# State-space scan beside a mixture-of-experts stage: the product with C on GpSimd, the product with B into PSUM, chunks of two states

### What does this kernel compute?

```python
# state-space block (B=4, L=512 steps, 512 channels, 16 states)
def step(state, inp):
    d, b, c, u = inp
    dA = jnp.exp(d[..., None] * A)
    state = state * dA + (d * u)[..., None] * b[:, None, :]
    y = jnp.einsum('bdn,bn->bd', state, c)
    return (state, y)
...
y = y + D[None, :, None] * x
# experts (x: 2048 x 512, F = 2048, two experts chosen)
h = jax.nn.gelu(jnp.einsum('nd,kdf->knf', x, w1s) + b1s[:, None, :])
y = jnp.einsum('knf,kfd->knd', h, w2s) + b2s[:, None, :]
out = jnp.einsum('nk,knd->nd', rw, y)
```

### What was edited?

In the expert stage the scan works in eight chunks of two states in place of four of four. VectorE's product with B goes into a PSUM bank, which the scan reads. The product with C runs on GpSimd, in place, once VectorE has come to the scan of the next chunk (`port_left`). In chunks 4, 5 and 6 of a unit GpSimd also adds the two products, and TensorE turns one tile of 512 steps in place of two. Four decay buffers and three state buffers share one region. The up product uses two PSUM banks in place of four. The additions of b2 are spread over the units, two in each.

```diff
+ND1, NH1 = 4, 3
...
+    h0 = v(sc, 4096, NH * NS * L, "p (s n t) -> p s n t", s=NH, n=NS)
+    st = v(sc, 4096, 2 * TT * L, "p (s n t) -> p s n t", s=2, n=TT)
...
+    dA1 = v(sc, 0, ND1 * NS * L, "p (s n t) -> p s n t", s=ND1, n=NS)
+    b2b = v(sc, ND1 * NS * L, 2 * L, "p (s t) -> p s t", s=2)
+    h1 = v(sc, (ND1 + 1) * NS * L, NH1 * NS * L, "p (s n t) -> p s n t", s=NH1, n=NS)
...
+    BANK_DOWN, BANK_Y, BANK_BX = 2, 5, 6
+    bx1 = v(ps, 512 * BANK_BX, NS * L, "p (n t) -> p n t", n=NS)
+    PAIRED, SUM_LAG = (4, 5, 6), 2
...
-            pe.wait_ge(p_ready[c % 2], m // 2 + 1 + CR_TWO)
-            for n in range(CH):
+            pe.wait_ge(c1_done, m + 1)
+            for n in range(1 if c in PAIRED else NS):
                 for t in range(TT):
-                    last = mm(bank[7][:, t * P:t * P + P], st[:, c % 2, n, t * P:t * P + P], ident[:, :],
+                    last = mm(bk[:, t * P:t * P + P], h1[:, m % NH1, n, t * P:t * P + P], ident[:, :],
                               is_transpose=True, start=False, stop=True, skip_group_check=True)
-            last.then_inc(st_free[c % 2], 1)
+            last.then_inc(sum1_done, 1)
+        def sums_after(p):
+            if p % 2 and p // 2 - SUM_LAG + NCH * w >= 0:
+                sum_chunk(p // 2 - SUM_LAG + NCH * w)
...
+                            n = FT * g + f
+                            pe.wait_ge(h_full, 8 * w + n - 2 + 1 + CR_HID)
                             for kd in range(KD):
-                                last = mm3(bank[f][:, :], [w1g[:, a, kd, f * P:f * P + P] for a in range(2)],
+                                last = mm3(bank[n % 2][:, :], [w1g[:, a, kd, f * P:f * P + P] for a in range(2)],
                                            [xT[:, a, kd, g * L:g * L + L] for a in range(2)], kd == 0, kd == KD - 1)
                             last.then_inc(up_done, 1)
-                            if g == 0 and f == 1 and w:
-                                sum_chunk(4 * w - 1)
-                            if g == 1 and f == 2:
-                                sum_chunk(4 * w)
+                            sums_after(n)
...
-                                last = mm3(bank[4 + n % 3][:, :], [hT[:, a, g, f, t * P:t * P + P] for a in range(2)],
+                                last = mm3(bank[BANK_DOWN + n % 3][:, :], [hT[:, a, g, f, t * P:t * P + P] for a in range(2)],
                                            [w2g[:, a, f, :] for a in range(2)], f == 0, f == FT - 1)
                             last.then_inc(down_done, 1)
-                            if n == 1:
-                                sum_chunk(4 * w + 1)
-                            if n == 6:
-                                sum_chunk(4 * w + 2)
-        sum_chunk(NC * NB * ET - 1)
+                            sums_after(2 * FT + n)
+        for m in range(STEPS - SUM_LAG, STEPS):
+            sum_chunk(m)
...
+        def exps(m):
+            u, c = m // NCH, m % NCH
             if c == 0:
-                act.wait_ge(pt_in1[et % 2], 16 * (2 * b + et // 2) + 16)
-            act.wait_ge(dA_free[s], m + CR_ONE)
-            exp4(s, pt[:, et % 2, 1, 1:], 1, et, c).then_inc(dA_ready[s], 1)
+                act.wait_ge(pt_in1[u % 2], 16 * (u // 2) + 16)
+            if m >= ND1:
+                act.wait_ge(scan1_done, m - ND1 + 1)
+            for n in range(NS):
+                last = A(dA1[:, m % ND1, n, 1:], pt[:, u % 2, 1, 1:], ACT.Exp, scale=negA[1][:, u % ET, NS * c + n:NS * c + n + 1])
+            last.then_inc(dA1_done, 1)
...
+        act.wait_ge(dA1_zero, 1)
+        for c in range(ND1):
+            exps(c)
         for j in range(NB):
             for k in range(NG):
                 w = 4 * j + k
-                exps(j, k, 0)
-                exps(j, k, 1)
                 split_hi(w2_in, 16 * w + 16, w2g[:, 0], stage, down_done, 8 * w + CR_DOWN, w2_hi)
                 if k == 0:
                     act.wait_ge(b1_in, 16 * j + 16)
-                    act.wait_ge(b2_used, j + 1 + CR_ONE)
                 for g in range(2):
                     for f in range(FT):
                         gelu(w, k, g, f)
                         if g == 0 and f == FT - 1 and w:
                             copy_y(w - 1)
                 split_hi(w1_in, 16 * w + 32, w1g[:, 0], stage, up_done, 8 * w + 8 + CR_UP, w1_hi)
-                exps(j, k, 2)
-                exps(j, k, 3)
+                for c in range(NCH * w + ND1, min(NCH * w + ND1 + NCH, STEPS)):
+                    exps(c)
...
-        def scan(b, et, c):
-            s, m = c % 2, 8 * b + 2 * et + c // 2
-            dve.wait_ge(dA_ready[s], m + 1)
-            dve.wait_ge(bx_ready[s], m + 1)
-            V.tensor_tensor_scan(flat(st[:, s]), flat(dA[:, s]), flat(st[:, s]), 0.0, ALU.mult, ALU.add).then_inc(dA_free[s], 1)
-        def times_c(b, et, c):
-            s, m = c % 2, 8 * b + 2 * et + c // 2
-            dve.wait_ge(dA_free[s], m + 1 + CR_ONE)
-            V.tensor_tensor(st[:, s], st[:, s], bc[:, 1, CH * c:CH * c + CH, :], ALU.mult).then_inc(p_ready[s], 1)
-        def b_times(b, et, c):
-            s, m = c % 2, 8 * b + 2 * et + c // 2
+        def b_times(m):
+            u, c = m // NCH, m % NCH
             if c == 0:
-                dve.wait_ge(q1_ready, ET * b + et + 1)
-            if et == 0:
-                dve.wait_ge(bc_in[c], 32 * b + 32)
-            dve.wait_ge(st_free[s], m + CR_ST)
-            V.tensor_tensor(st[:, s], pt[:, et % 2, 2:3, :].to_broadcast([P, CH, L]), bc[:, 0, CH * c:CH * c + CH, :],
-                            ALU.mult).then_inc(bx_ready[s], 1)
+                dve.wait_ge(q1_ready, u + 1)
+            if u % ET == 0:
+                dve.wait_ge(bc_in[c // 2], 32 * (u // ET) + 32)
+            if m:
+                dve.wait_ge(scan1_done, m)
+            V.tensor_tensor(bx1, pt[:, u % 2, 2:3, :].to_broadcast([P, NS, L]), bc[:, 0, NS * c:NS * c + NS, :], ALU.mult).then_inc(bx1_done, 1)
+        def scan(m):
+            dve.wait_ge(dA1_done, m + 1)
+            dve.wait_ge(bx1_done, m + 1)
+            if m >= NH1:
+                dve.wait_ge(sum1_done, m - NH1 + 1)
+            V.tensor_tensor_scan(flat(h1[:, m % NH1]), flat(dA1[:, m % ND1]), flat(bx1), 0.0, ALU.mult, ALU.add).then_inc(scan1_done, 1)
...
+                def add_b2(w, t):
+                    dve.wait_ge(b2_in, 16 * j + 16)
+                    dve.wait_ge(evac_done, 8 * w + CR_EV)
+                    xt = x_sb[:, HTILES * (1 - hf) + t, :]
+                    V.scalar_tensor_tensor(out=xt, in0=b2b[:, i], scalar=cf(t, cbias), in1=xt, op0=ALU.mult, op1=ALU.add).then_inc(b2_used, 1)
                 if j == 0:
                     dve.wait_ge(x_back, 32)
-                dve.wait_ge(b2_in, 16 * j + 16)
-                dve.wait_ge(evac_done, 32 * j + CR_EV)
-                for t in range(HTILES):
-                    xt = x_sb[:, HTILES * (1 - hf) + t, :]
-                    ins = V.scalar_tensor_tensor(out=xt, in0=b2b, scalar=cf(t, cbias), in1=xt, op0=ALU.mult, op1=ALU.add)
-                ins.then_inc(b2_used, 1)
-                dve.wait_ge(b2_used, j + 1 + CR_ONE)
                 for k in range(NG):
                     w = 4 * j + k
-                    b_times(j, k, 0)
-                    scan(j, k, 0)
-                    lo_hidden(w, 0, 0)
-                    times_c(j, k, 0)
-                    lo_hidden(w, 0, 1)
-                    lo_weights(w2_hi, w + 1, w2g, w2_lo)
-                    lo_hidden(w, 0, 2)
-                    b_times(j, k, 1)
-                    lo_hidden(w, 0, 3)
-                    scan(j, k, 1)
-                    lo_hidden(w, 1, 0)
-                    times_c(j, k, 1)
-                    lo_hidden(w, 1, 1)
-                    lo_hidden(w, 1, 2)
-                    lo_hidden(w, 1, 3)
-                    evac(w, 0)
-                    lo_weights(w1_hi, w + 2, w1g, w1_lo)
-                    evac(w, 1)
-                    b_times(j, k, 2)
-                    evac(w, 2)
-                    scan(j, k, 2)
-                    evac(w, 3)
-                    times_c(j, k, 2)
-                    evac(w, 4)
-                    b_times(j, k, 3)
-                    evac(w, 5)
-                    scan(j, k, 3)
-                    evac(w, 6)
-                    times_c(j, k, 3)
-                    evac(w, 7)
+                    for c in range(NCH):
+                        m = NCH * w + c
+                        b_times(m)
+                        if c < FT:
+                            if c == 0:
+                                lo_weights(w2_hi, w + 1, w2g, w2_lo)
+                            for f in ((2 * c - 1, 2 * c) if c else (0,)):
+                                lo_hidden(w, f // FT, f % FT)
+                            if c in (1, 3):
+                                add_b2(w, 2 * k + c // 2)
+                        if c == FT:
+                            dve.wait_ge(b2_used, 2 * w + 2)
+                            lo_hidden(w, 1, FT - 1)
```

(135 more changed lines are left out.)

### What does the profiler show before the change?

One profiled execution on the slowest core, in us unless ns is written; L12 is line 12 of the kernel. 1 busy time (PEld: TensorE's weight loads), 2 busy tenths in 40 slices (PEclk: granted clock), 3 DMA queues, 4 the chain that ended last, 5 costly groups with the idle time before them and its releaser, 6 DMA issues.

```text
span 2129.1 us, 26428 instructions
## 1 busy us (share of the span) xinstructions
PE 1910.1 (90%) x10514; PEld 1147.9 (54%) x10514; DVE 1551.5 (73%) x1321; ACT 1054.3 (50%) x1428; POOL 504.0 (24%) x222
## 2 busy tenths in 40 slices
PE   3998997998887699989998999999946999999999
PEld 1777776777686355545554555455523444444444
DVE  3777866866865799999999999999975545433333
ACT  3786686685774355545554555455523223312222
POOL 1689578468583000010000000100000000000000
PEclk8999998999997799999999999999967999999999
DMA  4113214214112811151125111511122111121111
GB/s 162 63 48 133 86 43 159 93 36 151 61 36 65 330 55 55 56 217 55 55 97 215 55 55 50 222 55 55 45 84 79 60 42 38 59 99 60 60 59 39
DMA packets 92574, 185.69 MB, mean 87 GB/s; under 512 B 10994, under 2 KB 27634, under 8 KB 88370
## 3 DMA queue, kind: packets, MB, share of 16 engines
q1 hardware_dynamic: 92466, 184.20, 24.8%
HBM read 152.32 MB, written 31.85 MB: 87 GB/s over the span
## 4 chain that ended last, share of the span: by engine, by line
PE 39%; DVE 39%; issue 7%; ACT 7%; POOL 5%; DMA 2%; SPq 1%; DVEq 0%; ACTq 0%; POOLq 0%
PE ps L755 25%; DVE st L1494 12%; DVE st L1509 6%; DVE st L1500 6%; PE ps L650 5%; DVE st L1343 3%; POOL st L1686 3%; DVE pool L1528 2%; PE ps L670 2%; DVE x_sb L1536 2%; DVE pool L1515 2%; PE ps L576 1%; ACT pool L1173 1%; POOL bc L1677 1%; ACT dA L1023 1%
## 5 line engine op out<-in xcount | busy, mean ns | idle before, releaser
L755 PE MATMUL ps<-pool 128*128 128x512 f16 x3840 | 849.5, 380 | 47.5 <-DVE x_sb L1536 21.9
L755 PEld LDWEIGHTS ps<-pool 128*128 128x128 f16 x3840 | 374.6, 98 | 495.0 <-DVE x_sb L1536 31.1
L1686 POOL TENSOR_TENSOR st<-st,bc 128x1024 f32<-128x1024 f32 x128 | 315.9, 2472 | 173.2 <-DVE st L1343 172.8
L1343 DVE TENSOR_TENSOR_SCAN st<-dA,ps 128x1024 f32<-128x1024 f32 x128 | 291.5, 2280 | 83.5 <-PE ps L670 72.8
L650 PEld LDWEIGHTS ps<-bc,x_sb 128*128 128x128 f32 x2048 | 260.2, 203 | 65.8 <-issue 48.0
L1494 DVE TENSOR_TENSOR_SCAN st<-dA,st 128x2048 f32<-128x2048 f32 x64 | 283.5, 4430 | 1.7
L650 PE MATMUL ps<-bc,x_sb 128*128 128x128 f32 x2048 | 271.8, 289 | 10.3 <-DVE st L1343 9.1
L1141 ACT ACTIVATE dA<-pt,negA 128x511 f32<-128x511 f32 x256 | 161.8, 709 | 194.0 <-DVE st L1494 182.1
L1737 POOL TENSOR_TENSOR pt<-pt 128x512 f32<-128x512 f32 x16 | 49.0, 3065 | 766.4 <-DMA pt<-prep 766.4
L1023 ACT ACTIVATE dA<-x_sb,negA 128x511 f32<-128x511 f32 x256 | 170.0, 713 | 82.6 <-DVE st L1343 82.2
L1162 ACT ACTIVATE pool<-ps,b1s 128x512 f32<-128x512 f32 x128 | 87.7, 686 | 190.1 <-DVE pool L1528 176.8
(11 more groups left out here) (143 smaller groups left out, 2006.8 us busy)
## 6 DMA issues: line engine op xcount, KB each, us to landing
pool<-in_w SPq DMA_DIRECT2D x33, 1024.0 KB, 5.4
bc<-bc SPq DMA_DIRECT2D x32, 1024.0 KB, 10.2
bc<-bc SPq DMA_DIRECT2D x32, 512.0 KB, 4.3
pool<-in_W1T SPq DMA_DIRECT2D x9, 1024.0 KB, 7.7
bc<-in_W3T SPq DMA_DIRECT2D x9, 1024.0 KB, 9.9
pt<-prep SPq DMA_DIRECT2D x16, 512.0 KB, 6.2
pool<-w2h SPq DMA_DIRECT2D x16, 512.0 KB, 4.8
pool<-in_inw SPq DMA_DIRECT2D x8, 512.0 KB, 3.8
```

Source lines behind the costliest of these rows:

```text
L755: ins = mm(out, wt[a], tok[b], start=(first and m == 0), stop=(last_k and m == 2))
L1343: V.tensor_tensor_scan(flat(h0[:, m % NH]), flat(dA0[:, m % ND]), ps[:, o:o + 2 * L], 0.0, ALU.mult, ALU.add).then_inc(scan_done, 1)
L1686: G.tensor_tensor(h0[:, m % NH, :, :], h0[:, m % NH, :, :], cb0[:, NS * c:NS * c + NS, :], ALU.mult).then_inc(c_done, 1)
```

### How long did it take before?

| | |
|---|---|
| time, median of three runs | 2130.95 us (2126.66 to 2132.68) |
| profiled execution | 2130.89 us, span 2129.1 us |
| busy, TensorE | 1910.1 us, 90% |
| busy, VectorE | 1551.5 us, 73% |
| busy, ScalarE | 1054.3 us, 50% |
| busy, GpSimd | 504.0 us, 24% |
| mean granted TensorE clock | 0.955 |

### What was expected?

TensorE was to bound the expert stage at 49.3 us a unit, VectorE needing about 48. Saving 2.8 us in each of 16 units gives 45 us, plus 10 for b2: 2131 - 55, about 2076 us, range 2045 to 2115.

### Did it help?

Slower: a run takes 3.6% more time than it did.

The changed kernel takes 2205.33 us, median of four runs (2205.15 to 2208.51), against 2130.53 us before: a ratio of 1.0357, 95% interval 1.0339 to 1.0375. It is 75 us slower, outside the range that was forecast. The profiled execution has a span of 2203.4 us at a mean granted clock of 0.934.

What follows compares the result with a forecast made beforehand.

Steps and rivals of the forecast that it cites:

- The product with C comes off VectorE, and TensorE then sets the pace at about 49.3 us a unit: Expert stage: four products, 9.2 us a unit, leave VectorE; TensorE then limits a unit at 49.3 us, 2.8 us less.
- VectorE's own work falls from 50.7 to 42.5 us: Expert-stage unit: 9.2 us of products leave; eight scans add 0.5 us, the product with B in eight halves perhaps 0.5.
- The two engines hold each other up; 4 us a unit: GpSimd and VectorE both reading SBUF: 4 us a unit allowed, GpSimd's product being a little longer than the scan beside it.
- 1.5 us of waits for ScalarE: In mid-unit VectorE waits 1.5 us for ScalarE, which brings what it needs to about 48 us a unit.
- The additions of b2 at each expert's head: Products with b2 before an expert's first unit, boundary stretch 1.1 us longer, now lie between tiles: 10 us gained in all.
- The strongest way to the other side: Two up-product banks, small chunks in fixed order: delays pass on, GpSimd blocks VectorE; 53 us a unit, about 2145 us; slower 0.10.

### Why was the prediction wrong?

The main cause: GpSimd's product does not start where the program seems to put it. The mark that releases it (`sem_inc` on VectorE, in the text just before the scan) is set when VectorE's queue comes past it, with up to three VectorE instructions not yet begun; in one chunk the product started 4.2 us before the scan. So the product runs beside the low parts of the hidden values (`lo_hidden`) and the product with B, which read two operands from SBUF, and each side is held until the other's instruction has ended. With GpSimd started on the completion of VectorE's last instruction ahead of the scan, and nothing else changed on VectorE but the mark left out, the kernel took 2061.7 us in place of 2205.3: all of the 75 us that the change lost, and 69 us more. This start is called the late start below.

The steps of the prediction, one by one:

- *The product with C comes off VectorE, and TensorE then sets the pace at about 49.3 us a unit.* Right in kind, but only with the late start: 48.1 us a unit, TensorE busy throughout, VectorE at 45.1 us. Neither the order of the work nor the two PSUM banks for the up product stood in the way.
- *VectorE's own work falls from 50.7 to 42.5 us.* Nearly right: without GpSimd's product it is 43.6 us. The scan takes 2280 ns as forecast. The product with B into PSUM takes 1.25 us undisturbed, 10.0 us a unit for eight, 0.9 us more than the four of 2.28 us before, where 0.5 us was allowed. The two additions of b2 that now stand in each unit, 1.5 us, were left out of the sum.
- *The two engines hold each other up; 4 us a unit, since the product is only a little longer than the scan beside which it starts.* This is the step that failed. Its premise, that the product starts beside the scan, holds for the order in the program's text and not for the time of the start. The low parts take 1.746 us where they take 0.687 us without the product, 8.5 us a unit; the product with B 1.702 us against 1.248 us, 3.6 us a unit. That is 12 us, not 4, and VectorE's 55.8 us sets the pace instead of TensorE. With the late start, where the premise holds, the term is 1.5 us (45.1 less 43.6).
- *1.5 us of waits for ScalarE.* The changed kernel shows 1.2 us in a unit; with the late start it is 2.6 us.
- *The additions of b2 at each expert's head: 1.1 us at a boundary, 10 us in all.* Too small: the window of 53.2 us that was read as the boundary unit ends some 4 us before that unit does. From first scan to first scan the unit at the head of an expert takes 57.0 to 57.6 us in the kernel before, against 51.1 to 52.1 us elsewhere, so a head costs 5 us. With the late start, units across the head of an expert take 48.1 to 48.2 us like the others, so the lump is gone.
- *The strongest way to the other side: GpSimd blocks VectorE in most chunks, 53 us a unit, 2145 us.* The right mechanism with a small price: 57.2 us a unit. It was also mixed with the banks and the fixed order. Of those, moving the first evacuation ahead while the starts stayed early gave 2218.9 us: TensorE's stop of 6.3 us a unit became three shorter ones of 6.7 us together. With the late start, and the order and the banks as they are, it is gone. So the stop followed VectorE's lateness and did not cause it.

Where the loss sits, by kernels that differ only in GpSimd's product: with the five starts beside the scans of chunks 0 to 4 on completion, 2101.3 us; with all eight, 2061.7 us; without the products altogether, 2057.3 us. So 104 us came from the collisions with the low parts and 40 us from those with the product with B, taken away in this order; the product itself costs some 4 us when it starts beside the scan, which is within the spread of the runs. When VectorE was made to wait for its own last instruction before the mark, the kernel took 2072.5 us: the early mark is the cause, and a wait on completion is the cheaper cure by 11 us.

The Trainium skill has both halves. "SBUF — State Buffer" (section "SBUF: two separate sides") says that whichever of GpSimd and a VectorE operation with two SBUF inputs starts first keeps the shared ports for its whole instruction; the traces agree: two low parts took 3.45 us beside a product of 2.48 us and 1.28 us without it, and the scan, which reads one operand from SBUF and one from PSUM, kept its 2.28 us beside the product. "PSUM — Partial Sum Buffer" (section "Engine vs sequencer instructions") says that a semaphore increment of the sequencer waits only for earlier instructions to be dispatched, not to end; the trace agrees: GpSimd was released 4.2 us before the scan that follows the mark.

### What carries over to other kernels?

A semaphore increment that was an instruction of its own told here where VectorE's queue stood, not what VectorE had finished. To time another engine's work, attach the increment to the instruction that must have ended, and let the other engine wait on that. When work goes to GpSimd, list for each VectorE operation beside it how many operands it reads from SBUF: those with two were held here where they met a GpSimd instruction; the scan and the evacuations, with one operand in PSUM, were not. Price a collision at the rest of the GpSimd instruction. An operation whose mean has grown while the profile shows no wait is the sign: look at what the other engine runs in that span.

### What did the hardware show beyond that?

A hold lies inside the span of the held instruction, so "busy" rose while work fell: VectorE 55.8 us a unit in the changed kernel against 45.1 us for the same instructions with GpSimd's product started on completion. TensorE's granted clock in a unit was 0.94 in the changed kernel and 1.00 with that start. Four stretches of one unit of the changed kernel, from before TensorE's stop to the return of the clock (window, us, busy of PE, PEld, DVE, ACT, POOL with their instructions, PEclk, DMA share, GB/s):

```profile
1030.20:1039.00 8.80, 8.80 (x46) 4.36 (x44) 8.77 (x6) 6.10 (x7) 4.45 (x2) 1.00 0.00 1
1039.00:1045.30 6.30, 0.04 (x1) 0.00 (x0) 6.30 (x5) 3.87 (x7) 1.14 (x2) 0.69 0.23 39
1045.30:1050.20 4.90, 4.87 (x20) 2.42 (x21) 4.81 (x3) 0.76 (x2) 4.82 (x3) 0.70 0.42 164
1050.20:1056.00 5.80, 5.80 (x31) 2.92 (x30) 5.71 (x5) 1.33 (x2) 4.92 (x3) 1.00 0.00 0
```

The mean granted clock is 0.69 in the 6.3 us in which TensorE stands still and 0.70 in the 4.9 us after it, so part of each ran at the 1.2 GHz level; then it is 1.00, the 2.4 GHz level, again. The first 12 matmuls after the stop took 4.18 us where 12 take 2.75 us elsewhere, 1.4 us a unit. No run took this away by itself, but it is unlikely to have set the time: VectorE was busy for 4.81 of those 4.90 us, and with the first evacuation moved ahead the clock in a unit rose to 0.97 while the kernel took 2218.9 us, longer than before that move.
